# Two quarters of each turned block placed from GpSimd's queue, two from SyncE's

### Which function is being tuned?

```python
inv_norm = jax.lax.rsqrt(jnp.maximum(jnp.sum(xf * xf, axis=-1, keepdims=True), EPS))
xn = xf * inv_norm
sim = jnp.einsum('bic,bjc->bij', xn, xn)
sim = jnp.power(jax.nn.relu(sim), GAMMA)          # GAMMA = 2
y = jnp.einsum('bij,bjc->bic', sim, t)            # t = xf @ W
...
x = x + _L0_conv_ref(_gn(x), L0_conv_kernel, L0_conv_bias)   # a 3x3 convolution
x = x + _L1_conv_ref(_gn(x), L1_conv_W)                      # self-similarity
x = x + _L2_conv_ref(_gn(x), L2_conv_W)                      # self-similarity
x = x + _L3_conv_ref(_gn(x), L3_conv_W_in, L3_conv_conv_w, L3_conv_conv_b, L3_conv_W_out)
```

### What does the change do?

In each layer the first four turned blocks (those that SyncE places between its other copies) are placed as before, all four quarters by SyncE. From the fifth on, SyncE places quarters 0 and 1 and GpSimd quarters 2 and 3. GpSimd does so behind its own work of the layer, the high and low parts of the image's second half. Each queue waits for the same two conditions as before. A second set of semaphores counts GpSimd's transfers, and whoever waits for a placed block waits for both. The bytes moved are the same.

```diff
--- before.py
+++ after.py
@@ -375,6 +375,7 @@
                              "x_added", "y_used", "z_used"))
         last_half_summed = sem("last_half_summed")
         turned = [sem(f"turned{i}") for i in range(TURN_SLOTS)]
+        turned_by_pool = [sem(f"turned_by_pool{i}") for i in range(TURN_SLOTS)]
 
 
         def wait_squared(eng, layer, step):
@@ -388,7 +389,11 @@
 
         def wait_turned(eng, n):
 
-            eng.wait_ge(turned[n % TURN_SLOTS], 16 * QUADS * (n // TURN_SLOTS + 1))
+            in_slot = range(n % TURN_SLOTS, n + 1, TURN_SLOTS)
+            by_pool = sum(QUADS // 2 for m in in_slot if placed_by_pool(m))
+            eng.wait_ge(turned[n % TURN_SLOTS], 16 * (QUADS * len(in_slot) - by_pool))
+            if placed_by_pool(n):
+                eng.wait_ge(turned_by_pool[n % TURN_SLOTS], 16 * by_pool)
 
         def wait_weights_used(eng, layer, step):
             if is_turned(step):
@@ -401,6 +406,22 @@
                 eng.wait_ge(turned_used, nth_turned(layer, step) + 1)
             else:
                 eng.wait_ge(pv_done, layer * STEPS + step + 1)
+
+        def placed_by_pool(n):
+            return n % len(TURNED) >= QUADS_AHEAD_OF[-1]
+
+        def place_quads(eng, queue, landed, layer, step, quads):
+
+            n = nth_turned(layer, step)
+            slot = n % TURN_SLOTS
+            if n >= TURN_SLOTS:
+                eng.wait_ge(turned_used, n - TURN_SLOTS + 1)
+            eng.wait_ge(quads_turned, n + 1)
+            run = QUARTER // QUADS if step in QUARTERED else BANK
+            for q in quads:
+                queue.dma_start(Pt[slot][:, q * run:(q + 1) * run],
+                                Pq[n % Q_SLOTS][q * QUAD:(q + 1) * QUAD, 0:QUADS * run].rearrange(
+                                    "r (b n) -> r b n", b=QUADS)).then_inc(landed[slot], 16)
 
         before_normed, before_ready, seq_first_ready, seq_second_ready, h_hi_ready, h_lo_ready = (
             sem(n) for n in ("before_normed", "before_ready", "seq_first_ready", "seq_second_ready", "h_hi_ready",
@@ -434,28 +455,16 @@
                     sp.dma_start(XR[C:HC, own], XS[0:C, own]).then_inc(queries_moved[i], 16)
                     sp.dma_start(XR[0:C, own], XS[C:HC, own]).then_inc(queries_moved[i], 16)
 
-                def place_quads(step):
-                    n = nth_turned(layer, step)
-                    slot = n % TURN_SLOTS
-                    if n >= TURN_SLOTS:
-                        sp.wait_ge(turned_used, n - TURN_SLOTS + 1)
-                    sp.wait_ge(quads_turned, n + 1)
-                    run = QUARTER // QUADS if step in QUARTERED else BANK
-                    for q in range(QUADS):
-                        sp.dma_start(Pt[slot][:, q * run:(q + 1) * run],
-                                     Pq[n % Q_SLOTS][q * QUAD:(q + 1) * QUAD, 0:QUADS * run].rearrange(
-                                         "r (b n) -> r b n", b=QUADS)).then_inc(turned[slot], 16)
-
                 for i in range(CHUNKS):
                     for n in range(QUADS_AHEAD_OF[i - 1] if i else 0, QUADS_AHEAD_OF[i]):
-                        place_quads(TURNED[n])
+                        place_quads(sp, nc.sync, turned, layer, TURNED[n], range(QUADS))
                     cols = chunk(CHUNKS + i)
                     sp.wait_ge(hi_ready[1], layer * CHUNKS + i + 1)
                     sp.dma_start(XS[0:C, cols], XR[C:HC, cols]).then_inc(keys_moved[i], 16)
                     sp.wait_ge(lo_ready[1], layer * CHUNKS + i + 1)
                     sp.dma_start(XR[0:C, cols], XS[C:HC, cols]).then_inc(queries_moved[CHUNKS + i], 16)
                 for step in TURNED[QUADS_AHEAD_OF[-1]:]:
-                    place_quads(step)
+                    place_quads(sp, nc.sync, turned, layer, step, range(QUADS // 2))
 
 
             for n in range(OWN):
@@ -497,6 +506,8 @@
                     pool.wait_ge(hi_ready[1], layer * CHUNKS + i + 1)
                     nc.gpsimd.tensor_tensor(XS[rows, at], Xn[rows, cols], XR[rows, at], ALU.subtract).then_inc(
                         lo_ready[1], 1)
+                for step in TURNED[QUADS_AHEAD_OF[-1]:]:
+                    place_quads(pool, nc.gpsimd, turned_by_pool, layer, step, range(QUADS // 2, QUADS))
 
         @block.scalar
         def _(act):
```

### What does the profiler show before the change?

One profiled execution on the slowest core, in us unless ns is written; L12 is line 12 of the kernel. 1 busy time (PEld: TensorE's weight loads), 2 busy tenths in 40 slices (PEclk: granted clock), 3 DMA queues, 4 the chain that ended last, 5 costly groups with the idle time before them and its releaser, 6 DMA issues.

```text
span 422.4 us, 6879 instructions; the slowest of 8 cores (417.9 to 422.4 us)
## 1 busy us (share of the span) xinstructions
PE 405.8 (96%) x2752; PEld 215.6 (51%) x2752; DVE 362.2 (86%) x304; ACT 293.6 (70%) x274; POOL 25.3 (6%) x35
## 2 busy tenths in 40 slices
PE   8999999889999999999899899989999999999996
PEld 8577444334555545455357444334545545455474
DVE  2676996779999999889977996889999999999776
ACT  1416999677668976689316999677668976689324
POOL 4200350000000000000000250000000000000000
PEclk9999999999999999999999999999999999999999
DMA  7500277899983889858820177888885898858801
GB/s 207 157 1 2 51 171 161 191 205 236 210 226 91 183 217 215 223 120 192 228 65 2 45 170 166 194 238 208 217 216 119 198 225 227 214 135 190 223 1 26
DMA packets 42048, 67.20 MB, mean 159 GB/s; under 512 B 5344, under 2 KB 11808, under 8 KB 42016
## 3 DMA queue, kind: packets, MB, share of 16 engines
q1 hardware_dynamic: 42016, 66.76, 66.2%
HBM read 3.83 MB, written 0.26 MB: 10 GB/s over the span
## 4 chain that ended last, share of the span: by engine, by line
PE 61%; SPq 16%; DVE 9%; DMA 7%; issue 4%; ACT 2%; DVEq 0%
PE PS L1113 19%; PE PS L1133 18%; PE PS L1071 17%; SPq L445 12%; DMA turned_P<-Pq 4%; DMA turned_P<-in_strips_dram 3%; SPq L456 2%; DVE Pq L775 2%; DVE P L788 2%; PE PS L915 2%; DVE X L796 2%; PE PS L992 2%; SPq L454 1%; PE PS L1189 1%; PE PS L1147 1%
## 5 line engine op out<-in xcount | busy, mean ns | idle before, releaser
L775 DVE STREAM_TRANSPOSE Pq<-P 128x2048 f32<-128x2048 f32 (+1 forms) x64 | 236.5, 3737 | 25.0 <-DMA turned_P<-Pq 18.9
L569 ACT ACTIVATE R<-PS 128x1024 f32<-128x1024 f32 (+1 forms) x144 | 137.0, 995 | 61.9 <-PE PS L1071 61.9
L1113 PE MATMUL PS<-P,TW 128*64 128x512 f32 (+1 forms) x560 | 130.3, 580 | 0.0
L579 ACT ACTIVATE P<-R 128x2048 f32<-128x2048 f32 (+1 forms) x68 | 126.7, 1863 | 2.2
L1071 PE MATMUL PS<-XS 128*64 128x512 f16 (+1 forms) x576 | 114.0, 374 | 3.5 <-ACT R L569 3.1
L1133 PE MATMUL PS<-turned_P,TW 128*64 128x512 f32 (+1 forms) x464 | 108.7, 580 | 6.4 <-DMA turned_P<-Pq 5.8
L1071 PE MATMUL PS<-XR,XS 128*64 128x512 f16 (+1 forms) x576 | 114.7, 373 | 0.0
L1113 PEld LDWEIGHTS PS<-P,TW 128*64 128x64 f32 x560 | 46.8, 137 | 65.9 <-issue 63.5
L796 DVE SCALAR_TENSOR_TENSOR X<-PS,y_unscale,X 64x512 f32<-64x512 f32 (+1 forms) x84 | 60.8, 724 | 7.3 <-PE PS L1133 2.5
L1133 PEld LDWEIGHTS PS<-turned_P,TW 128*64 128x64 f32 x464 | 37.5, 137 | 47.5 <-issue 30.9
L1071 PEld LDWEIGHTS PS<-XS 128*64 128x64 f16 x576 | 39.6, 110 | 39.1 <-issue 15.6
(11 more groups left out here) (107 smaller groups left out, 150.1 us busy)
## 6 DMA issues: line engine op xcount, KB each, us to landing
turned_P<-Pq SPq DMA_DIRECT2D x224, 256.0 KB, 4.6
turned_P<-Pq SPq DMA_DIRECT2D x32, 64.0 KB, 2.2
turned_P<-in_strips_dram SPq DMA_DIRECT2D x3, 512.0 KB, 10.6
XR<-XS SPq DMA_DIRECT2D x20, 64.0 KB, 2.0
X<-in_x_dram SPq DMA_DIRECT2D x4, 256.0 KB, 4.2
turned_P<-in_strips_dram SPq DMA_DIRECT2D x1, 640.0 KB, 8.6
XS<-XR SPq DMA_DIRECT2D x8, 64.0 KB, 3.8
out_dram<-X SPq DMA_DIRECT2D x4, 64.0 KB, 2.0
```

The lines of the kernel that those rows point to most:

```text
L569: nc.scalar.activation(tiles_of(Rr[at % R_SLOTS], step, e), PS[:, bank:bank + 2, 0:cols].rearrange("p z (c n) -> p z c n", n=HALF_BANK), A ...
L579: nc.scalar.activation(Pp[at % P_SLOTS][:, cols], Rr[at % R_SLOTS][:, cols], ACT.Square).then_inc(sq_done, 1)
L775: nc.vector.transpose(Pq[n % Q_SLOTS][:, 0:squares].rearrange("p (b j k r) -> p k j b r", b=QUADS, j=tiles, k=tiles), Pp[at % P_SLOTS][:, ...
L1113: ins = mm(sums.rearrange("p (c n) -> p c n", n=HALF_BANK), TW[:, half, tile, :], tiles_of(Pp[at % P_SLOTS], step, jj // HALF_TILES)[:, jj ...
```

### What were the times without the change?

| | |
|---|---|
| time, median of 3 runs | 423.71 us (421.93 to 429.65) |
| time of the profiled execution | 424.23 us |
| its span on the slowest core (cores: 417.9 to 422.4) | 422.4 us |
| TensorE busy | 405.8 us (96%) |
| VectorE busy | 362.2 us (86%) |
| ScalarE busy | 293.6 us (70%) |
| GpSimd busy | 25.3 us (6%) |
| share of the 16 DMA engines' span taken by the one queue of transfers | 66.2% |
| chain that ended last | PE 61%; SPq 16%; DVE 9%; DMA 7% |

### What happened to the run time?

Run time went up by 0.97%.

The change made the kernel slower by 1.0%: 427.0 us median against 422.1 us for the kernel before on the same chip, ratio 1.0097, 95% interval 1.0068 to 1.0126. The forecast was 422 us from 423.7 us, so the sign was wrong.

What follows compares the result with a forecast made beforehand. TensorE was taken to bound the kernel where the change acts. From 423.7 us, 2 us were subtracted for a third of TensorE's 5.8 us of waits for placed blocks, giving about 422 us, range 414 to 436.

Steps and rivals of the forecast that it cites:

- the sign: Whole kernel: 422 us forecast from 423.7 us, so slightly faster; chances faster by over 2% 0.14, within 2% 0.61.
- the steady part gains nothing: From 100 to 150 us TensorE is busy for all of the 50 us at the full clock, and bounds the kernel.
- SyncE issues 25 quarters in 30.5 us without a gap, 1.22 us each: SyncE's row in the timeline, read as gapless issuing: 4.9 us a block, about the time of a step.
- a full queue more than slow issuing: SyncE's issue times were taken to show a full queue, since the DMA engines are at 0.78 to 0.86.
- transposes don't lock GpSimd out: GpSimd's 1.04 us operation ran inside three transposes, which took 4.0 us each, no more than usual.
- If a third of the 5.8 us returns, that is 2 us: TensorE waits 5.8 us for placed blocks in the whole span; a third returning would save 2 us.
- the later landing: GpSimd's quarters may land later than before, which may cost as much as the 2 us gained.
- hidden behind the two steps of lag: Quarters landing a microsecond late, without holding up every block, were said to cost nothing, hidden by two steps of lag.
- GpSimd slower than half a step for one transfer: At 2.7 us each, two take 5.4 instead of 4.9 us; 56 blocks add 28 us, 452 us. Slower by over 2%: 0.25.

### Why was the prediction wrong?

Main cause of the measured outcome: in the fifth to tenth turned block of each layer, where the DMA engines already ran at 0.85 to 0.88 of their time (first layer, 56 to 100 us, kernel before), the second queue lets the next block's quarters share the engines with the block that TensorE waits for next. With the second queue in these six blocks alone the kernel took 427.6 us against 423.2 us, as much as the whole loss; with it in the other 22 blocks alone 422.3 us. With ScalarE's queue in place of GpSimd's the loss was the same, 427.2 against 422.4 us. On core 1, in the second layer, the last quarter of the fourth block was issued 3 us later than before and landed 7.1 us after its issue instead of 4.9 us. TensorE's longest wait for a placed block there grew from 1.3 us at most, over all cores, to between 1.8 and 5.5 us, and on the seven cores where it was 2.2 us or more the granted clock fell to 0.50 for some microseconds after it. (Not every such wait did that: in the first layer core 7 waited 3.6 us and kept its clock.) The slowest core of the kernel pays for stall and clock together.

Point by point:

- That the steady part gains nothing held: TensorE was busy for 50.00 of 50 us before and after. The Trainium skill, page DMA: Bandwidth & Descriptors, section Issuing engines are not separate DMA queues, says that the transfers of all issuing engines run on the same 16 DMA engines and interleave, and that issuing on several engines saves only the sequencer's time; in this part the trace agrees.
- "SyncE issues 25 quarters in 30.5 us without a gap, 1.22 us each" was a misreading of one merged row. In it SyncE also waits for VectorE's transposes; over the kernel its median issue took 1.0 us, and 0.6 us after the change. The conclusion, a full queue more than slow issuing, fits the single issues of 2.5 us beside the shortest of 0.54 us, but no run tests it.
- That transposes don't lock GpSimd out held: all 112 issues of GpSimd on core 6 took 0.54 to 0.73 us, though VectorE was busy for 95 of the 100 us from 100 to 200 us.
- The step that failed is "If a third of the 5.8 us returns, that is 2 us", with which the sum became 423.7 - 2. The 5.8 us that TensorE waited for placed blocks were all taken as something that a second queue shortens, and the later landing, named beside it, had no term. A part did return: at the end of the first layer six of eight cores had waited 0.8 to 2.3 us, and after the change none over 0.7 us. At the start of the layers the waits grew instead. There the engines had a backlog of bytes ahead of the block, and the second queue put the next block's bytes beside the one needed. On core 1 the wait at the first layer's end went from 1.6 us to nothing and the others from 2.6 to 8.3 us.
- The sentence that later quarters stay "hidden behind the two steps of lag" held only where the engines had no such backlog. From 100 to 200 us on core 1 SyncE's quarters took 6.0 us to land instead of 4.7 us and TensorE stayed busy throughout. In the first blocks there was no lag left: TensorE already waited for them. With the second queue in the last 22 blocks alone two cores of eight still waited once for 2.1 and 2.7 us, where it set in at a DMA share of 0.94.
- The clock had no term in the sum. Before, the waits for placed blocks in this stage were 1.3 us at most and the clock stayed at 1.00. In the changed kernel's second layer core 1 needed 167.8 us from its first similarity product to its last, 160.4 us before; its waits for placed blocks in it grew from 0.5 to 5.8 us, which leaves 2.1 us for the clock. On core 7 it was 166.0 and 161.4 us, with waits of 4.2 and 1.4 us, which leaves 1.8 us. So on these two of the slowest cores the stall is the larger part. Both are estimates by subtraction; two cores of the kernel with the second queue in the six blocks alone, set side by side, give about 2.6 us.
- The forecast went by one core, the one with 5.8 us of waits. The time is that of the slowest of eight, and the loss falls unevenly: 418.8 us on a core whose clock stayed, 425.5 us on another.
- The rival that the prediction named, GpSimd slower than half a step for one transfer (452 us), did not come: two issues took 1.08 us, and a quarter of GpSimd's landed in 4.7 us when only two of SyncE's were still under way.

The Trainium skill, page DMA: Bandwidth & Descriptors, section Queues, rings and completion order, says that each DMA engine goes round-robin between the queue rows that have work. The landings agree: 7.1 us for SyncE's quarter beside GpSimd's, 7.8 us beside ScalarE's, 4.9 us with one queue. How the clock and the stall divide the loss of the median stays open, since the run made for it, with small products on TensorE ahead of the long wait, was mis-sized (429.4 us; its products took 4.53 us a layer against 2.4 us planned). For single cores the traces give the estimates above, no more.

### What carries over to other kernels?

A second queue for transfers that already fill the DMA engines takes away the order in which blocks land. Where the consumer needs them one by one and already waits, keep one queue in that stretch; where lag hides the landing, it neither helped nor harmed here; at the end of a layer, where the one queue ran late, it took away waits of 0.8 to 2.3 us on six of eight cores. Before reading a row of issues as one piece of work, look at the single durations and at what the issuing engine waits for. Before trusting a small gain from shortened waits, look at the longest single wait on each core: bunching the same waits into one can cost the clock as well.

### What was not expected of the hardware?

GpSimd's transfers of the same quarters went in fewer packets. Queues of core 6, the changed kernel (packets, MB, share of 16 engines):

```profile
q1 hardware_dynamic: 25888, 40.54, 38.3%
q0 software_dynamic: 8192, 26.22, 26.1%
```

That is 3.2 KB a packet against 1.6 KB on SyncE's queue, 42016 packets for 66.76 MB before. The share per MB hardly differs (0.94 and 1.00 points), and the loss isn't explained by it: the data rate from 100 to 200 us was 190 GB/s (before 191 GB/s).
